# Four held steps, stores by part, key layout by tile and masks by halves in a four-layer kernel on eight cores

## The edit

- The second run of steps begins four steps earlier: the last four steps of tile 2 (`HELD`) run after the attention of tile 1, with the chain to tile 3 between them, in place of filler. The sum of tile 2's first twelve steps is copied aside and added at the end.
- `regroup` stores each part as soon as it is there, and loads the keys in two pieces and then the queries. The scratch in memory and the tiles in SBUF are laid out by tile, so that the 8 heads by 512 positions of a row are contiguous.
- The first 14 maxima beside the second layer are computed in pairs, in two banks, and all of them are placed earlier.
- The causal mask is added by two matmuls of 64 rows each, one row half after the other, in the scores and in the later maxima; before, by one matmul of 128 rows.
- The low parts of the weights' third and fourth quarters go from GpSimd to VectorE, in half-width instructions beside steps 4 to 21. GpSimd's order before the first step is another: the roots of the first tile's norm come ahead of the second quarter's last low parts, and a multiply of the first layer goes to VectorE. The end of that layer's value product moves behind the first step's product.
- The places of the projections, the filler and the banks of the maxima change accordingly.

```diff
+HELD = 4
+RUNS = ((0, FIRST_STEP[TILES + 1] - HELD), (FIRST_STEP[TILES + 1] - HELD, STEPS))
...
-LEFT = {"stats9": 0, "norm9": 2, "T10": 3, "h3": 3, "up": (4, 4, 5, 5), "hid1": (4, 4, 5, 5), "gelu": 6,
+LEFT = {"T9": 1, "stats9": 1, "norm9": 2, "T10": 3, "h3": 3, "up": (4, 4, 5, 5), "hid1": (4, 4, 5, 5), "gelu": 6,
         "down": (8, 8, 9, 9), "y": 9, "T13": 10, "x1": 10}
+LOW_AT = (4, 5, 6, 7, 8, 9, 14, 17, 18, 19, 20, 21)
...
 M_BANKS, S_BANKS = (0, 1, 2), (S_BANK, Y_BANK, A_BANK)
-ALONE = 6
+BESIDE_BANKS = (A_BANK, S_BANK)
+ALONE = 4
...
+M_PAIRED = 14
+SCORES_ALONE = len(max_items(1)) // 2 - ALONE // 2 + 5
+M_BESIDE = M_ALONE + 2 * SCORES_ALONE
...
+    for c, k in enumerate(LOW_AT):
+        put(PER * k + 1, 0, "w_low", (2 + c // 6, c % 6 // 2, c % 2))
...
-        todo += [(split - per + k, 0, "maxima", (n * per + k,)) for k in range(per)]
+        for m in range(n * per, (n + 1) * per):
+            if m >= M_PAIRED:
+                todo.append((MAXIMA_AT + m, 0, "maxima", (m,)))
+            elif m % 2 == 0:
+                todo.append((MAXIMA_AT + m, 0, "maxima", (m, m + 1)))
...
-    for k in range(ALONE):
-        put(PER * FIRST_STEP[TILES] + ALONE_AT + 2 * k, 0, "maxima", (M_EARLY + k,))
-    todo, per = [], len(max_items(1)) // 2
+    for k in range(0, ALONE, 2):
+        put(PER * FIRST_STEP[TILES] + ALONE_AT + k, 0, "maxima", (M_EARLY + k, M_EARLY + k + 1))
+    todo, per, free = [], len(max_items(1)) // 2, 0
     for g in range(NG):
         n, m, i = NG + g, M_EARLY // 2 + g * per, S_EARLY // 2 + g * per
         split = (g + 1) * per - ALONE // 2
-        first = split + SCORES_LATER_2
+        first = max(split + SCORES_LATER_2, free)
+        assert g or first == SCORES_ALONE
+        free = first + per
         for k in range(per):
             if 2 * (m + k) >= M_ALONE:
                 todo.append((split - per + k, 0, "maxima", (2 * (m + k), 2 * (m + k) + 1)))
@@ -199,15 +218,19 @@
         todo += [(split, 1, "split", n), (split + MT_LATER_2, 1, "mT", n)]
         if g + 1 < NG:
             done = first + per - 1 + VALUES_LATER_2
-            todo += [(done + 1, 5, "o_out", n), (done + 2, 6, "oT", n)]
-    todo += [(at, 4, "warm", ("in turn", WARM_EACH)) for at in range(WARM_TO)]
-    between[1] += [("table", ACT.Exp), ("yout", 2), ("yT", 2)] + [(name, i) for _, _, name, i in sorted(todo)]
-    between[1] += [("table", ACT.Silu), ("o_out", UNITS - 1), ("oT", UNITS - 1)]
-    for name, i in CHAIN[1]:
-        if name in WARM_CHAIN:
-            between[1].append(("warm", ("alone", WARM_CHAIN[name])))
-        between[1].append((name, i))
+            todo += [(done, 4, "o_out", n), (done + 1, 6, "oT", n)]
+    todo += [(0, 5, "down", RUNS[0][1] - 1), (0, 6, "ypart", 2)]
+    todo += [(p, 7, "warm", 2) for p in range(1, SCORES_ALONE)]
+    between[1] += [("table", ACT.Exp)] + [(name, i) for _, _, name, i in sorted(todo, key=lambda e: e[:2])]
+    held = RUNS[1][0]
+    between[0] += [("gate", 0), ("silu", 0), ("up", 0)]
+    between[1] += [("gate", held), ("table", ACT.Silu), ("o_out", UNITS - 1), ("oT", UNITS - 1), ("silu", held),
+                   ("up", held), CHAIN[1][0]]
+    for (name, i), at in zip(CHAIN[1][1:], CHAIN_HELD):
+        put(PER * held + at, 1, name, i)
+    put(PER * FIRST_STEP[TILES + 1] + 2, 1, "ysum", 2)
+    put(PER * FIRST_STEP[TILES + 1] + 3, 1, "yT", 2)
...
-PROJ_AT = ((2, "yout"), (4, "yT"), (4, "stats"), (8, "norm"), (13, "xT"), (15, "k"), (17, "q"),
-           (20, "rest"), (20, "second"), (22, "v"))
-PROJ_AT_2 = ((2, "yout"), (6, "yT"), (6, "stats"), (7, "norm"), (10, "xT"), (12, "k"), (12, "q"),
-             (19, "rest"), (19, "second"), (19, "v"))
-MAXIMA_AT, MT_LATER, SCORES_LATER, VALUES_LATER = 39, 4, 8, 1
+PROJ_AT = ((2, "yout"), (4, "yT"), (4, "stats"), (8, "norm"), (13, "xT"), (15, "q"), (16, "k"),
+           (17, "rest"), (18, "second"), (21, "v"))
+PROJ_AT_2 = ((2, "yout"), (4, "yT"), (4, "stats"), (7, "norm"), (12, "xT"), (14, "q"), (15, "k"),
+             (16, "rest"), (17, "second"), (20, "v"))
+MAXIMA_AT, MT_LATER, SCORES_LATER, VALUES_LATER = 34, 4, 8, 1
 MT_LATER_2, SCORES_LATER_2, VALUES_LATER_2 = 2, 5, 1
-CHAIN_AT, ALONE_AT = (3, 7, 8, 12, 14), 37
-WARM_FIRST = (20, 5, 8, 8, 16, 4)
-WARM_EACH, WARM_TO = 2, 11
-WARM_CHAIN = {"cT": 4, "cproj": 5, "fT": 14}
+CHAIN_AT, ALONE_AT = (3, 7, 8, 12, 14), 33
+CHAIN_HELD = (0, 0, 3, 6)
+WARM_FIRST = (20, 5, 8, 13, 8, 4)
...
-        qd = nc.dram_tensor("qd", (len(PAIRS), D, OWN), BF16, kind="Internal").ap()
-        kd = nc.dram_tensor("kd", (len(PAIRS), D, S), BF16, kind="Internal").ap()
+        qd = nc.dram_tensor("qd", (TILES, len(PAIRS), D, NQ), BF16, kind="Internal").ap()
+        kd = nc.dram_tensor("kd", (TILES, len(PAIRS), D, NT), BF16, kind="Internal").ap()
...
             def regroup(t):
-                done, got = G[f"stored{t}"], G[f"loaded{t}"]
-                tok, mine = slice(t * NT, (t + 1) * NT), slice(t * NQ, (t + 1) * NQ)
-                kf, qf = kd.rearrange("r f t -> f r t"), qd.rearrange("r f t -> f r t")
+                got = G[f"loaded{t}"]
+                kf, qf = kd[t].rearrange("r f t -> f r t"), qd[t].rearrange("r f t -> f r t")
+                def store(dst, rows, part, width, done):
+                    sp.dma_start(dst[:, rows, :], part.unsqueeze(1).to_broadcast(
+                        [P, len(range(len(PAIRS))[rows]), width])).then_inc(done, 16)
+                def load(dst, src, lo, hi):
+                    rows = src.rearrange("r (d e h) t -> e (r d) h t", e=2, h=NG * 2)
+                    for e in range(2):
+                        r = e * HALF
+                        sp.dma_start(dst[r + lo * HD:r + hi * HD, t, :, :], rows[e, lo * HD:hi * HD]).then_inc(got, 16)
+                sp.wait_ge(G["k_first"], t + 1)
+                store(kf, slice(0, 3), k_part[:, 0, :], NT, G[f"k01_stored{t}"])
+                sp.wait_ge(G["q_first"], t + 1)
+                for rows in (slice(0, 4, 3), slice(5, 6)):
+                    store(qf, rows, q_part[:, 0, :], NQ, G[f"q_stored{t}"])
+                sp.wait_ge(G["k_second"], t + 1)
+                store(kf, slice(3, 5), k_part[:, 1, :], NT, G[f"k01_stored{t}"])
+                sp.wait_ge(G["q_second"], t + 1)
+                store(qf, slice(1, 5, 3), q_part[:, 1, :], NQ, G[f"q_stored{t}"])
                 sp.wait_ge(G["k_third"], t + 1)
-                sp.wait_ge(G["k_second"], t + 1)
-                for i, rows in ((0, slice(0, 4, 3)), (0, slice(5, 6)), (1, slice(1, 5, 3)), (2, slice(2, 3))):
-                    copies = len(range(len(PAIRS))[rows])
-                    sp.dma_start(kf[:, rows, tok], k_part[:, i, :].unsqueeze(1).to_broadcast([P, copies, NT])
-                                 ).then_inc(done, 16)
+                store(kf, slice(5, 6), k_part[:, 2, :], NT, G[f"k2_stored{t}"])
                 sp.wait_ge(G["q_third"], t + 1)
-                sp.wait_ge(G["q_second"], t + 1)
-                for i, rows in ((0, slice(0, 3)), (1, slice(3, 5)), (2, slice(5, 6))):
-                    copies = len(range(len(PAIRS))[rows])
-                    sp.dma_start(qf[:, rows, mine], q_part[:, i, :].unsqueeze(1).to_broadcast([P, copies, NQ])
-                                 ).then_inc(done, 16)
-                sp.wait_ge(done, 7 * 16)
-                for e in range(2):
-                    r, hs = e * HALF, slice(e * NG * 2, (e + 1) * NG * 2)
-                    sp.dma_start(q_all[r:r + QK_ROWS, :, mine],
-                                 qd.rearrange("r (d h) t -> (r d) h t", h=HEADS)[:, hs, mine]).then_inc(got, 16)
-                    sp.dma_start(k_all[r:r + QK_ROWS, :, tok],
-                                 kd.rearrange("r (d h) t -> (r d) h t", h=HEADS)[:, hs, tok]).then_inc(got, 16)
+                store(qf, slice(2, 3), q_part[:, 2, :], NQ, G[f"q_stored{t}"])
+                sp.wait_ge(G[f"k01_stored{t}"], 2 * 16)
+                load(k_all, kd[t], 0, 4)
+                sp.wait_ge(G[f"k2_stored{t}"], 16)
+                load(k_all, kd[t], 4, 6)
+                sp.wait_ge(G[f"q_stored{t}"], 4 * 16)
+                load(q_all, qd[t], 0, 6)
...
-            for m in range(3):
-                low_part(0, m)
-            pool.wait_ge(s["a_a2"], 1)
-            low_part(1, 0)
+            low_part(0, 0)
             inner_norm(2, "a_mv9", 0, False)
             inner_norm(4, "a_mv5", 1, False)
+            pool.wait_ge(s["a_n9"], SUB)
             pool.wait_ge(s["a_n5"], BLK)
+            low_part(0, 1)
+            low_part(0, 2)
+            low_part(1, 0)
+            roots(f, 0, SUB, SUB, mv, lnw)
+            pool.wait_ge(f["norm"], SUB)
+            pool.wait_ge(s["a_meanq"], 2)
             low_part(1, 1)
+            pool.wait_ge(s["a_meank"], 2)
             low_part(1, 2)
-            low_part(2, 0)
-            pool.wait_ge(s["rinv_loaded"], 16)
-            pool.wait_ge(s["a_cumq"], 2)
```

(187 more changed lines are left out.)

49 lines of the change are left out of this document (27 added, 22 removed).

## The computation

```python
def _L0_attn_a_ref(...):              # per batch element, x: (1024, 128)
    h = _ln(x, ln_conv_g, ln_conv_b)
    x = x + causal_grouped_conv(h, conv_w, taps=4, groups=4) + conv_b
    h = _ln(x, ln_attn_g, ln_attn_b)
    q, k, v = (h @ W.T + b for W, b in ((Wq, bq), (Wk, bk), (Wv, bv)))
    scale = jnp.arange(1, S + 1)[None, :, None]
    pooled_q = jnp.cumsum(q, axis=1) / scale
    pooled_k = jnp.cumsum(pooled_q * k, axis=1) / scale
    x = x + pooled_k * v
    h = _ln(x, ln_boom_g, ln_boom_b)
    return x + gelu(h @ Wb.T + bb) @ Wu.T + bu      # 128 -> 512 -> 128

def _L0_attn_b_ref(x, w_in, w_out):   # 16 heads of 8, causal, ALiBi
    q, k, v = split(x @ w_in.T)
    attn = softmax(q @ k.T / sqrt(8) + alibi_bias)
    return (attn @ v) @ w_out.T

def _L0_ffn_ref(x, Wg, Wu, Wd):       # 8 experts, 128 -> 512 -> 128 each, summed
    for wg, wu, wd in zip(Wg, Wu, Wd):
        acc = acc + (silu(x @ wg) * (x @ wu)) @ wd
    return acc

# x: (4, 1024, 128) f32
x = x + _L0_attn_a_ref(_layernorm(x), ...)
x = x + _L0_ffn_ref(_layernorm(x), Wg, Wu, Wd)
x = x + _L0_attn_b_ref(_layernorm(x), w_in, w_out)
x = x + _L0_ffn_ref(_layernorm(x), Wg, Wu, Wd)
```

## Where the time went without the edit

| what | us |
|---|---|
| time before, median of 2 runs (lowest, highest) | 459.24 (456.68, 461.79) |
| profiled execution, its own time | 453.05 |
| its span, slowest core | 451.2 |
| spans of the eight cores | 442.3 to 451.2 |
| TensorE busy | 397.4 (88%) |
| VectorE busy | 215.5 (48%) |
| ScalarE busy | 205.3 (46%) |
| GpSimd busy | 143.4 (32%) |
| mean granted clock of TensorE, slowest core | 0.960 |

### One profiled run, no edit

One profiled execution on the slowest core, in us unless ns is written; L12 is line 12 of the kernel. 1 busy time (PEld: TensorE's weight loads), 2 busy tenths in 40 slices (PEclk: granted clock), 3 DMA queues, 4 the chain that ended last, 5 costly groups with the idle time before them and its releaser, 6 DMA issues.

```text
span 451.2 us, 6280 instructions; the slowest of 8 cores (442.3 to 451.2 us)
## 1 busy us (share of the span) xinstructions
PE 397.4 (88%) x2403; PEld 270.2 (60%) x2403; DVE 215.5 (48%) x425; ACT 205.3 (46%) x362; POOL 143.4 (32%) x159
## 2 busy tenths in 40 slices
PE   5775978999999998799999999797888988788995
PEld 5544465667888786344455468797632323357995
DVE  2469367657666742455432234543377664003331
ACT  2270746555555564024435455364212546643542
POOL 3266747101000666122212235465120000003554
PEclk9896999999999999899999999899698989989999
DMA  7990000004000018000000000019000000000000
GB/s 145 314 295 22 0 2 1 0 1 62 0 1 0 0 57 144 12 1 2 1 3 1 1 0 1 0 45 159 9 1 3 3 3 2 13 1 0 1 1 12
DMA packets 16440, 14.88 MB, mean 33 GB/s; under 512 B 1414, under 2 KB 13926, under 8 KB 16358
## 3 DMA queue, kind: packets, MB, share of 16 engines
q1 hardware_dynamic: 15980, 14.03, 13.3%
q10 hardware_dynamic: 432, 0.47, 0.6%
HBM read 11.82 MB, written 2.67 MB: 32 GB/s over the span
## 4 chain that ended last, share of the span: by engine, by line
PE 61%; DVE 13%; DMA 8%; ACT 7%; POOL 4%; issue 3%; SPq 2%; POOLq 0%; DVEq 0%
PE ps L744 7%; PE ps L746 7%; PE ps L745 6%; PE ps L895 5%; PE ps L925 4%; PE ps L848 4%; DMA k_all<-kd 4%; PE ps L780 4%; PE ps L901 4%; PE ps L781 3%; PE ps L782 3%; PE ps L633 3%; PE ps L856 3%; PE ps L962 2%; DMA x<-in_hidden 2%
## 5 line engine op out<-in xcount | busy, mean ns | idle before, releaser
L620 POOL TENSOR_TENSOR h_lo<-hid,h_hi 128x512 fp32r<-128x512 f32 x64 | 82.1, 1285 | 164.3 <-ACT h_hi L1108 164.3
L1102 ACT ACTIVATE sg<-ps 128x512 f32<-128x512 f32 x87 | 52.0, 598 | 103.3 <-PE ps L746 102.9
L744 PE MATMUL ps<-xn_hi,w_hi 128*128 128x512 f32 (+1 forms) x256 | 92.4, 361 | 2.9 <-DVE xn_lo L1228 1.1
L745 PE MATMUL ps<-xn_lo,w_hi 128*128 128x512 f32 (+1 forms) x256 | 87.6, 342 | 0.0
L746 PE MATMUL ps<-xn_hi,w_lo 128*128 128x512 f32 (+1 forms) x256 | 87.4, 341 | 0.0
L1362 DVE TENSOR_TENSOR hid<-sg,ps 128x512 f32<-128x512 f32 x87 | 59.4, 683 | 55.7 <-PE ps L746 54.3
L1173 ACT ACTIVATE pr<-ps 128x512 f32<-128x512 f32 x80 | 44.7, 596 | 52.6 <-PE ps L901 35.7
L1108 ACT CAST h_hi<-hid 128x512 fp32r<-128x512 f32 x96 | 58.9, 614 | 9.5 <-DVE hid L1362 8.9
L744 PEld LDWEIGHTS ps<-xn_hi,w_hi 128*128 128x128 f32 x256 | 49.5, 193 | 13.5 <-DVE hid L1362 2.1
L746 PEld LDWEIGHTS ps<-xn_hi,w_lo 128*128 128x128 f32 x256 | 49.4, 193 | 5.4
L745 PEld LDWEIGHTS ps<-xn_lo,w_hi 128*128 128x128 f32 x256 | 49.5, 194 | 4.8 <-issue 0.7
(11 more groups left out here) (160 smaller groups left out, 464.1 us busy)
## 6 DMA issues: line engine op xcount, KB each, us to landing
w_raw<-in_Wg SPq DMA_DIRECT2D x4, 512.0 KB, 10.1
w_raw<-in_Wu SPq DMA_DIRECT2D x4, 512.0 KB, 9.1
w_raw<-in_Wd SPq DMA_DIRECT2D x4, 512.0 KB, 10.8
k_all<-kd SPq DMA_DIRECT2D x4, 384.0 KB, 7.5
kd<-k_part SPq DMA_DIRECT2D x4, 256.0 KB, 2.6
q_all<-qd SPq DMA_DIRECT2D x4, 192.0 KB, 5.3
x<-in_hidden SPq DMA_DIRECT2D x2, 256.0 KB, 6.4
rinv<-in_rinv SPq DMA_DIRECT2D x1, 512.0 KB, 11.8
```

Of the source, the lines that this page charges most:

```text
L620: g.tensor_tensor(h_lo[:, k % H_BUFS, :], hid[:, k % 4, :], h_hi[:, k % H_BUFS, :].bitcast(F32), ALU.subtract).then_inc(f["hlo"], 1)
L744: pe.matmul(dst[:, at], w_hi[m][:, w], x_hi[:, tok], start=True, stop=False)
L745: pe.matmul(dst[:, at], w_hi[m][:, w], x_lo[:, tok], start=False, stop=False)
L1102: a.activation(sg[:, k % 2, :], gate_bank(k), ACT.Silu).then_inc(f["gated"], 1)
```

## A guess before measuring

TensorE bounds the kernel wherever its work is ready, so gains lie in its waits and filler. Terms 4 - 2 + 7 + 2 + 5 + 2 = 18 us off 459 gave 441 us, 8 times in 10 between 430 and 453.

## Measured

Change in run time: -11.7%.

| | before | after |
|---|---|---|
| time, median (lowest, highest), us | 460.36 (453.22, 479.93), 10 runs | 413.45 (402.79, 415.63), 11 runs |
| ratio after to before, 95% interval | | 0.883 (0.869 to 0.897) |
| span of a core at full clock, median, us | 445.3 (22 cores) | 398.5 (64 cores) |

What follows compares the result with a forecast made beforehand.

Steps and rivals of the forecast that it cites:

- The regrouping: Queries and keys of both tiles, stored and reloaded: two TensorE waits go almost wholly, 7 us; idle time and clock, 2 more.
- The chain itself: From tile 1's roots to its keys' landing, 32 us: 4 us off the load and 4 off the stores.
- a clock of 0.87: TensorE from 286 to 324 us: the rest of the idle time and this clock give 2 us.
- The masks: Attention scores: masks by halves keep both row halves of TensorE at work, 2 us, an allowance.
- The held steps: Four last steps of tile 2, 7.7 us, moved into the chain from 399 to 413 us; 5 us counted.
- The start: Before the first step, GpSimd's new order wins 4 us; low parts on VectorE beside steps 4 to 21 cost 2.
- The way by which the kernel was to end slower: VectorE falls behind in steps 4 to 21, twelve steps end before the keys land: 470 us; slower had chance 0.04.

## Looking back

### Why the prediction was wrong: a wait can cost its clock too, and a mask costs its change of rows

The direction was right and the size was not: 18 us were forecast, some 47 came (445.3 to 398.5 us on cores at full clock, a ratio of 0.895; the ratio of the times is 0.883 with an interval of 0.869 to 0.897). The largest single cause of the gain is the new regrouping, the way in which queries and keys are stored and read back: put alone into the kernel before it saved 14.7 us, and with it alone taken out of the kernel after, that became 16.6 us slower; 9 us were counted for it. The second is the mask by halves: 10.6 us alone, 11.7 us when undone, and 2 us counted, the term that was furthest off. Point by point:

1. **The regrouping** was counted as 7 us for two waits of TensorE and 2 us for all that lies around them, the clock among it. The chain itself was judged well: from the roots to the first matmul of tile 1's maxima it was 31.9 us on a core of the kernel before and 22.7 us after, 9.2 us less where 8 were forecast; and the two waits, 7.6 us, went down to 0.7 on that core. The step that failed is the price of a wait. TensorE's granted clock fell behind each of them: in the kernel before it was 0.66 in the 5 us behind one wait and 0.67 in the 4 us that hold the end of the other; with the old regrouping in the kernel after it was 0.50 for two windows of 4 us behind a wait of 5.67 us, and a matmul of 256 columns took 0.41 us instead of 0.28. With the new regrouping alone in the kernel before, the clock around both places was 1.00 on one core; on another it fell once, behind a wait of 2.98 us for a norm that left the first core's clock at 1.00, so not every wait costs this. The Trainium skill, "TensorE: Matmul & The Clock Gate", section "HAM oscillation — how this bites in real kernels", describes a kernel in which waits for a DMA put the array back to half its clock, so that the work behind each starts slow; the traces here agree for the waits for keys, with the numbers above. The prediction had a clock of 0.87 over 38.00 us around the second wait, which is up to 4.9 us of full clock (an estimate, 38.00 x 0.13; a part of it is idle time), and gave it, with the idle time there, 2 us; the first wait's clock it left out. By the windows of one core of the kernel before, the clock behind the two waits cost some 3.4 us (an estimate, length times missing clock): with the 7.6 us of waits that makes 11.0 of the 14.7 us, and the rest is open. Which part of the new regrouping brings more, the earlier stores, the longer runs or the load of the keys in two pieces, was not tried.

2. **The masks** were given 2 us with no row behind them. What costs is the change between matmuls of 63 and of 128 rows: with whole masks each score and each mask of 128 columns starts 0.16 us behind the other, with masks of 64 rows a score and its two masks take 0.18 us. The reason that the prediction gave, both row halves at work, cannot be the one in the attention of tile 0, where scores and masks are issued one row half at a time; an item of four masked scores fell there from 1.15 or 1.28 us, by the product behind it, to 0.78 us, and an item of two from 0.63 or 0.75 to 0.55 us. Over the 24 items that is 5.6 us, beside 5.3 us by which that stage grew with whole masks. The Trainium skill, "TensorEngine Tiling (Array Packing)", section "Key Properties", says "Mode switching requires drain"; the spacing agrees with it. The timeline of before had this spacing, and the prediction did not look at it:

```profile
215.00 0.23 PE L895 MATMUL ps<-q_all,k_all 63*128 63x128 bf16 x1
215.16 0.23 PE L901 MATMUL ps<-mask_k,identb 128*128 128x128 bf16 x1
215.32 0.23 PE L895 MATMUL ps<-q_all,k_all 63*128 63x128 bf16 x1
```

3. **The held steps**, the last four steps of tile 2 put beside the chain from tile 1's attention to tile 3, were counted as 5 of their 7.7 us; without them the kernel was 6.5 us slower. This step held, with its reason: the chain takes 9.3 us with them and 7.6 us without, with GpSimd's low part of 1.30 us ahead of the roots.

4. **The start** was counted as 4 us won by GpSimd's new order, less 2 for the low parts of the weights moved to VectorE. Over the cores at full clock, eight before and four after, the net is 2.1 us (146.5 to 144.4 us at the addition of tile 0), so the 2 us came, but by two errors that cancel: the low part of the first tile's input came at 53.4 us instead of 59.5, 6.1 us earlier and not 4, and the stage behind it, which has the low parts on VectorE, took 90.8 us instead of 87.0, 3.8 us more and not 2 (that the low parts are the reason was not tested). The way by which the kernel was to end slower, by steps that run out before the keys land, hardly came: in tile 1 TensorE waited at most 1.3 us for queries on any core, and on one core not at all.

5. **What had no term**: in the attention of tile 1 the output copy was moved one place ahead, which is worth 2.0 us by medians and 3.4 by means; with the copy put back, TensorE waits 4.7 us for it instead of 0.6.

The parts measured one by one, 16.6 + 11.7 + 6.5 + 2.0 from the kernel after and 2.1 of the start, make 38.9 of the 47 us. The other 8 us are not isolated; the maxima in pairs beside the second layer, the earlier places and the fewer filler matmuls lie in it, and the single figures need not add.

### To carry to other kernels

A wait of the matmul engine can cost more than its length: here the waits for keys were followed by work at half the clock, and a wait of 2.98 us for a norm was on some cores and not on others. Read the granted clock in the window after each long wait, on more than one core, before you price its removal. Where small matmuls of few rows alternate with matmuls of all rows, compare the starts of neighbours in the timeline with what they stream; splitting the full-height one into row halves can be faster although it doubles the instructions. Give no term of a sum a size without a row, however small it looks, and read a stage's gain from several cores: one core's start showed 4 us here where the median showed 2.
